# Five of six multiplications by inverse scalers in cross-attention, given to GpSimd

## What was changed

GpSimd multiplies parts 7 to 11 in a loop at the start of the stage; VectorE keeps part 6, with a semaphore of its own. In `cross_orders` only scale 0 is left in VectorE's list; the others are taken as known at fixed times (3.6 us each, and the third matrix not before 16 us). As the scheduler plays with these, the three orders can come out otherwise.

```diff
-def nf4_scale(nc, k, w, nf4):
-    return nc.vector.tensor_tensor(by_block(w), by_block(w), of_part(nf4.inv, k), ALU.mult)
+def nf4_scale(engine, k, w, nf4):
+    return engine.tensor_tensor(by_block(w), by_block(w), of_part(nf4.inv, k), ALU.mult)
...
-SLOW_UNTIL, STACKED_AT, THIRD_AT = 22.0, (4.2, 8.5, 16.0, 20.0), 16.0
+SLOW_UNTIL, STACKED_AT, THIRD_AT, SCALES_TAKE = 22.0, (4.2, 8.5, 16.0, 20.0), 16.0, 3.6
...
-        "scale": list(range(parts)), "form": list(planes),
+        "scale": [0], "form": list(planes),
...
+    of_third = parts - PARTS
+    for i in range(1, parts):
+        known["scale", i] = SCALES_TAKE * (i + 1) if i < of_third else THIRD_AT + SCALES_TAKE * (i - of_third + 1)
...
         def wait_for_slot(engine, i, j):
-            engine.wait_ge(part_scaled, i + 1)
+            engine.wait_ge(*((part_scaled, i) if i else (first_scaled, 1)))
             after(engine, plane_summed, STEPS * i + j - PLANE_SLOTS + 1)
...
+            def scale_part(k):
+
+                if k < 2 * PARTS:
+                    pool.wait_ge(rest_in, 16)
+                if k == 2 * PARTS:
+                    pool.wait_ge(w3_in, 16)
+                nf4_scale(G, k, part(k), nf4).then_inc(part_scaled, 1)
...
             low_wq()
+            for k in range(ATT_PARTS + 1, CROSS_END):
+                scale_part(k)
             clear(pool, spent + [nf4_step])
...
-            def scale_part(i, k):
-                if i == 0:
-                    dve.wait_ge(first_in, 16)
-                if i == 1 and k % PARTS:
-                    dve.wait_ge(rest_in, 16)
-                if k == 2 * PARTS and ATT_PARTS < 2 * PARTS:
-                    dve.wait_ge(w3_in, 16)
-                nf4_scale(nc, k, part(k), nf4).then_inc(part_scaled, 1)
+            def scale_first():
+                dve.wait_ge(first_in, 16)
+                nf4_scale(V, ATT_PARTS, part(ATT_PARTS), nf4).then_inc(first_scaled, 1)
```

More of the change, by code:

```diff
@@ L176, in nf4_operation @@
     if j == 0:
-        return nf4_scale(nc, k, w, nf4)
+        return nf4_scale(V, k, w, nf4)
     if j == 1:
@@ L1514, in cross_attention_and_feed_forward @@
          inv_done, masked, scaled, x2_done, w1_in, w1_ready, w1_taken, w2_ready, w2_taken, done_in, first_in, rest_in, w3_in,
-         part_scaled, act_counted, dve_counted, plane_formed, plane_summed, chunk_summed, part_joined) = signals.sems(
+         first_scaled, part_scaled, act_counted, dve_counted, plane_formed, plane_summed, chunk_summed, part_joined) = signals.sems(
             "filled stat eps_done rstd_done xn_done pp_ready pp_done hi_done lo_done q_0 q_1 q_2 q_3 wq_hi wq_lo xh_done xl_done "
@@ L1518, in cross_attention_and_feed_forward @@
             "inv_done masked scaled x2_done w1_in w1_ready w1_taken w2_ready w2_taken done_in first_in rest_in w3_in "
-            "part_scaled act_counted dve_counted plane_formed plane_summed chunk_summed part_joined")
+            "first_scaled part_scaled act_counted dve_counted plane_formed plane_summed chunk_summed part_joined")
         (f_stat, f_eps, f_rstd, f_xn, f_turned, fxh_done, fxl_done, a_ready, b_ready, sil_done, hf_done, hT_ready, hh_done, hl_done,
@@ L1880, in carry_out @@
                     if what == "scale":
-                        scale_part(i, ATT_PARTS + i)
+                        scale_first()
                     elif what == "count":
```

## The program it belongs to

```python
x = x + attn(layernorm(x), ...)
x = x + xattn(layernorm(x), ctx, mask, ...)
x = x + ffn(layernorm(x), weight1, weight2, weight3)

def nf4_roundtrip(w):                             # weight1, weight2, weight3: 1408*512 numbers each
    blocks = w.reshape(-1, 64)
    scalers_1 = max(abs(blocks), axis=1)
    ...                                           # scalers rounded to 8 bits and rebuilt: deq_scalers
    scaled = blocks / scalers_1[:, None]          # the change moves this step
    idx = argmin(abs(scaled[..., None] - NF4))    # nearest of 16 levels
    return NF4[idx] * repeat(deq_scalers, 64)

a, b = x @ w1.T, x @ w2.T
y = (silu(a) * b) @ w3.T
```

## The kernel as it stood

| what | value |
|---|---|
| time, median of 2 runs | 419.83 us (419.75 to 419.9) |
| the profiled execution: its own time | 422.26 us |
| its span on the slowest core | 420.7 us (other cores from 409.4) |
| TensorE busy in the span | 353.2 us (84%) |
| VectorE busy | 332.7 us (79%) |
| ScalarE busy | 140.1 us (33%) |
| GpSimd busy | 29.4 us (7%) |
| shares of the span in the chain that ended last | TensorE 26%, VectorE 3%, issue 2%, ScalarE 2%, DMA 1% |

### Its profile

The page is one execution under the profiler, slowest core; times in us unless marked ns, Lnnn a source line. Parts: engine busy times, 40 slices in busy tenths (PEclk is TensorE's granted clock), DMA queues, the critical chain, the costliest instruction groups (busy, mean ns, idle before and its releaser), DMA issues. The chain is left out here.

```text
span 420.7 us, 5895 instructions; the slowest of 8 cores (409.4 to 420.7 us)
## 1 busy us (share of the span) xinstructions
PE 353.2 (84%) x1711; PEld 218.5 (52%) x1720; DVE 332.7 (79%) x491; ACT 140.1 (33%) x219; POOL 29.4 (7%) x51
## 2 busy tenths in 40 slices
PE   0897889749989999999998685048999999999995
PEld 0442337737866586667674652034423334367774
DVE  2186866997997999899988879669988999997422
ACT  0210111001103110311032130238977999983220
POOL 1002000000201020102013020200000010010000
PEclk9998998968989999999999699585599999999999
DMA  6768789584072022005014039568100000000001
GB/s 181 265 177 238 250 248 361 119 235 135 7 262 87 16 100 70 0 2 162 9 52 131 35 49 102 112 215 237 50 2 25 4 25 28 2 26 2 0 2 50
DMA packets 14834, 42.83 MB, mean 102 GB/s; under 512 B 5016, under 2 KB 5728, under 8 KB 12116
## 3 DMA queue, kind: packets, MB, share of 16 engines
q1 hardware_dynamic: 14228, 41.90, 34.5%
q10 hardware_dynamic: 576, 0.56, 0.5%
HBM read 35.31 MB, written 2.91 MB: 91 GB/s over the span
## 5 line engine op out<-in xcount | busy, mean ns | idle before, releaser
L986 PE MATMUL a_pj<-a_xT,ae_chunks 128*128 128x256 f32 x256 | 61.7, 399 | 2.3 <-DMA ae_chunks<-in_wqk 2.3
L986 PEld LDWEIGHTS a_pj<-a_xT,ae_chunks 128*128 128x128 f32 x256 | 50.4, 201 | 10.1 <-issue 2.7
L1913 DVE TENSOR_REDUCE x_mx<-x_pairs 128x2 f32<-128x1024 f32 x32 | 37.8, 1216 | 4.5 <-PE x_pairs L2060 4.5
L940 PE MATMUL a_pj<-ae_chunks,a_xT 128*128 128x512 f32 x64 | 33.1, 674 | 6.7 <-DMA ae_chunks<-in_wg 4.8
L2103 PE MATMUL x_ps<-x_planes,q_identb 128*128 128x512 bf16 (+1 forms) x135 | 36.5, 370 | 0.5 <-issue 0.2
L1671 ACT ACTIVATE x_E<-x_pairs 128x1024 f32<-128x1024 f32 x32 | 32.3, 1031 | 6.8 <-PE x_pairs L2081 6.7
L940 PE MATMUL a_pj<-ae_wv,a_xT 128*128 128x512 f32 x64 | 29.2, 601 | 0.4 <-DVE a_rm L660 0.4
L2103 PEld LDWEIGHTS x_ps<-x_planes,q_identb 128*128 128x128 bf16 x144 | 13.2, 98 | 26.2 <-issue 19.9
L940 PEld LDWEIGHTS a_pj<-ae_chunks,a_xT 128*128 128x128 f32 x64 | 13.4, 216 | 24.8 <-issue 24.8
L660 DVE TENSOR_TENSOR a_rm<-a_pj,a_rope 128x1024 f32<-128x1024 f32 x16 | 19.5, 1218 | 6.7 <-PE a_pj L986 6.7
L2060 PE MATMUL x_pairs<-c_K,x_Q 53*128 53x512 f32 x64 | 18.9, 603 | 5.6 <-DMA x_Q<-xo_q_low 3.5
(11 more groups left out here) (209 smaller groups left out, 654.5 us busy)
## 6 DMA issues: line engine op xcount, KB each, us to landing
ae_chunks<-in_wqk SPq DMA_DIRECT2D x8, 1024.0 KB, 11.2
ae_chunks<-in_wg SPq DMA_DIRECT2D x4, 1024.0 KB, 10.2
ae_wv<-in_wv SPq DMA_DIRECT2D x4, 1024.0 KB, 10.1
a_wo<-in_wo SPq DMA_DIRECT2D x4, 1024.0 KB, 8.1
a_lev<-in_w SPq DMA_DIRECT2D x3, 704.0 KB, 7.3
a_aw<-in_w SPq DMA_DIRECT2D x3, 704.0 KB, 7.0
a_wt<-in_w SPq DMA_DIRECT2D x6, 352.0 KB, 3.1
weights_scratch<-a_wt SPq DMA_DIRECT2D x6, 352.0 KB, 4.1
```

Of the source, the lines that this page charges most:

```text
L940: last = mm(pj[:, t, :], xT[:, c, t * P:(t + 1) * P], w[:, c, :], start=c == 0, stop=c == C - 1)
L986: last = mm(pj[:, j % 2, b * T:(b + 1) * T], w[:, c, j * P:(j + 1) * P], xT[:, c, :], start=c == 0, stop=c == C - 1)
L1913: V.reduce_max(mx[:, u % 2, at:at + 9:8], place_of("score", u, p), AX_X).then_inc(pm_done, 1)
```

## A guess before measuring

The prediction took TensorE's work as the bound from 297 us on, with only its 3.3 us of idle time to win. It took 2.3 us of that: 419.8 - 2.3 = 417.5 us, range 413.5 to 421.0 us.

## On the chip

Run time went up by 2.3%.

The change makes the kernel slower: the ratio of its time to that of the kernel before is 1.0227, with a 95% interval of 1.018 to 1.0273, about 9.5 us of 419.8. The forecast was 417.5 us, with a range up to 421.0. The changed kernel's undisturbed runs took 428.0 to 433.2 us; the median over all its runs, 433.23 us, also holds executions in which the cores of one die were disturbed, and the ratio leaves those out.

What follows compares the result with a forecast made beforehand.

Steps and rivals of the forecast that it cites:

- GpSimd and VectorE slow each other: In the 18 us in which both work on the parts; would end at about 422.5 us; slower by over 2%: 0.04.
- half as long again over 18 us: VectorE's slowdown while GpSimd also works on the parts: 9 us lost against 6.4 us saved.
- the relief that was to be set against it: Multiplications taken off VectorE: 8.1 us in all, of which four, 6.4 us, lie in full stretches.
- 2.3 us of TensorE's 3.3 us of idle time can be won: TensorE's gaps, 2.67 us from 297 to 372 us and 0.67 us from 388 to 405 us; some would be refilled.
- TensorE's work stays: From 297 us on, TensorE's matmuls make up most of the chain of waits, so VectorE's 6.4 us cannot be won.
- GpSimd would be through by about 315 us, and nothing new has to be waited for: Five multiplications on GpSimd, 18 us, end before parts 9 to 11 are wanted; GpSimd is otherwise free before about 345 us.
- The new orders of the engines: Orders of all three engines worked out anew: planes come earlier, some counting can pass from ScalarE to VectorE.

## Review

### Why the prediction was wrong

The main cause of the slowdown: GpSimd's multiplications, 2.5 to 2.8 us each, hold VectorE's plane operations, from SBUF to SBUF, until the instruction on GpSimd ends. In the changed kernel four such operations and what stands between them take 9.27 us on the slowest core instead of 1.94, and the stage from the start of cross-attention to the end takes 156.6 us instead of 149.3. Adding four GpSimd multiplications that nobody needs to the kernel before, with a fill of the tile they work on, gave a ratio of 1.0229, beside 1.0227 for the change; the fill cost about 2 us of it, and from the first row maximum to the end that kernel took 8.0 us longer. Splitting each of GpSimd's multiplications into 11 instructions brought the changed kernel down to 1.0067.

The Trainium skill, in "SBUF — State Buffer", section "Who interferes with whom", says that VectorE and GpSimd share a pair of SBUF ports as an exclusive lock for a whole instruction, that `tensor_scalar` in its two-port modes takes it, and that `tensor_reduce` on this chip never does. The traces agree: the plane operations, which are `tensor_scalar`, wait for GpSimd's instruction to end, and the row maxima, which are `tensor_reduce` and read PSUM, stay at 1.22 us each beside it. Which mode an operation runs in, no trace of this case shows. The page puts a difference of two operands in SBUF under the lock as well, against a GpSimd instruction that reads SBUF. That agrees too: VectorE's difference begun at 276.84 us in the changed kernel took 1.09 instead of 0.69 us and ended 0.54 us after GpSimd's first multiplication.

Point by point:

- "GpSimd and VectorE slow each other" was named as the strongest way to the other side, at 422.5 us, and given a chance of 0.04 of being slower by over 2%. This is the step that failed: the contention came, with a stall of 7.3 us on the slowest core. It was set aside on evidence that did not bear on it: the VectorE multiplication with its usual 1.61 us began at 345.01 us, and GpSimd's mask product in the same window had run from 341.83 to 343.12 us. They did not overlap. A window shows what lies in a stretch, not what runs side by side. The timeline of the kernel before has only these operations beside that product:

```profile
341.43 0.52 DVE L1225 TENSOR_SCALAR x_planes<-x_planes 128x1408 bf16<-128x1408 uint16 x1
341.83 1.29 POOL L1749 TENSOR_TENSOR x_att<-x_att,c_mb 128x512 f32<-128x512 f32 x1 [70.05 <-DMA x_att<-x_raw]
342.14 0.69 DVE L1812 SCALAR_TENSOR_TENSOR x_third_raw<-x_ps,n_deq 128x512 bf16<-128x512 f32 x1 [0.19 <-PE x_ps L2103]
342.75 2.35 DVE L1913 TENSOR_REDUCE x_mx<-x_pairs 128x2 f32<-128x1024 f32 x2
```

  One had begun before it, and the other two read PSUM. No 16-bit operation from SBUF to SBUF began beside it, so this stretch could not rule the contention out, and its silence was read as an answer. An earlier stretch of the same trace, in self-attention, shows the contention:

```profile
195.26 0.52 DVE L165 TENSOR_SCALAR a_pos<-a_wt 128x1408 bf16<-128x1408 bf16 x1
195.61 1.07 POOL L577 TENSOR_TENSOR a_prob<-a_okn,a_okmax 128x512 f32<-128x512 f32 x1 [21.80 <-DVE a_okmax L687]
195.69 1.37 DVE L168 TENSOR_SCALAR a_lev<-a_wt 128x1408 uint16<-128x1408 bf16 x1
```

  VectorE's operation begun at 195.69 us, beside a GpSimd difference, is of the same kind and size as the plane operations; it took 1.37 us instead of 0.52 and ended 0.38 us after the difference. Each core has three such. And at the start of cross-attention, beside a GpSimd difference of 1.26 us, the first of VectorE's two normalizations took 1.40 us and the second 0.53.
- Its price was worked out as a rate, half as long again over 18 us for a loss of 9 us. It came as a few waits of a whole instruction: about 7.3 us from four operations. That the size was near is luck, as the mechanism behind it was another, and the relief that was to be set against it was not there.
- "2.3 us of TensorE's 3.3 us of idle time can be won" also failed. With VectorE relieved of nearly all of the five multiplications and nothing else changed, the ratio was 1.000 (0.9982 to 1.0018), and TensorE's idle time from 347 to 372 us stayed at 1.19 us beside 1.20. The new orders gave back little of it: with each GpSimd multiplication split into 11 instructions, the stage behind the stall took 121.7 to 122.0 us on the seven cores without a fall of the clock, beside 122.1 to 122.7 before. That TensorE's work stays, whatever VectorE sheds, was right; that its gaps were VectorE's to fill was not.
- "GpSimd would be through by about 315 us, and nothing new has to be waited for" held for the data: the last multiplication ended at 301.13 us. A multiplication took 2.55 us when nothing held it, less than the 3.6 us estimated. The wait that came was for the engine's access, which no semaphore shows.
- The new orders of the engines were taken as harmless. With the stall undone, GpSimd's instructions being cut short or split, the stage takes 149.3 to 149.8 us on 11 of 16 cores, beside a median of 149.3 before, so the orders neither won nor lost there. On the other five cores, four with the instructions cut short and one with them split, TensorE's granted clock fell to 0.5 between 314 and 322 us and the stage took 153.7 to 153.9 us. No core of the kernel before, and none of the changed kernel, did that in the profiled executions.

What stays open: the profiled execution shows 7.3 us of the loss, by the medians of the cores, and the ratio stands for about 9.5 us. The times behind the ratio spread more after the change, 428.0 to 433.2 us, than before, 418.8 to 422.1. Falls of the clock in executions that were not profiled would fit that: in the three longest, 430.4 to 433.2 us, the slowest core has a mean granted clock of 0.899 to 0.903, and in the three shortest, 428.0 to 428.7 us, 0.906 to 0.912. But no trace of the changed kernel shows such a fall, and why the clock falls on some cores only was not tried.

### What to carry to other kernels

Before moving work from VectorE to GpSimd, list which of VectorE's operations will run beside it. In these traces the plane operations and normalizations, from SBUF to SBUF, and differences of two tiles in SBUF waited for the end of the GpSimd instruction, and long GpSimd instructions one after the other held VectorE at each. Not every operation did: the row maxima kept their 1.22 us, and a reciprocal from SBUF to SBUF kept its 3.34 us beside a mask product. Look through the whole trace for such pairs, not only through the stage that is changed. If the two have to overlap, short instructions limit the wait, as 128 columns instead of 1,408 did here. And ask first what the relief is worth: one run with the work cut out of the busy engine answers that before any question of where to put it, and here the ratio was 1.000.

### What the hardware did that was not expected

- GpSimd and VectorE took turns, instruction by instruction: once GpSimd had four multiplications queued, each of VectorE's plane operations waited for one of them, 2.87, 2.86 and 2.66 us instead of 0.52. GpSimd lost little, 2.82 instead of 2.55 us each.
- A plain fill on GpSimd does it too: a memset of 2,816 columns, 2.44 us, held VectorE's normalization in f32, so that two operations took 4.24 instead of 1.86 us. Here VectorE got no turn in between: the first of the two, begun beside a GpSimd difference, waited for its end and for the fill behind it, and took 3.79 us instead of 1.40.
- A GpSimd root over one column, 0.81 us, held nothing: a plane operation begun beside it in the kernel before took its usual 0.52 us.
- A VectorE operation that waits in this way is recorded as busy, not as idle: VectorE's busy time from 297 to 330 us rose to 29.85 us with less work to do. The mean duration of one form, compared across stretches, shows it where the busy share hides it.
- TensorE's clock fell from 2.4 to 1.2 GHz in the middle of the stage on some cores and not on others that ran the same program: 41 matmuls in 13 us beside 67.
